# Local attention: which engine writes the 32 keys in front of the next tile's keys

**Trace summary.** One profiled execution on the slowest core, in us unless ns is written; L12 is line 12 of the kernel. 1 busy time (PEld: TensorE's weight loads), 2 busy tenths in 40 slices (PEclk: granted clock), 3 DMA queues, 4 the chain that ended last, 5 costly groups with the idle time before them and its releaser, 6 DMA issues. The chain is left out here.

```text
span 7726.9 us, 223077 instructions
## 1 busy us (share of the span) xinstructions
PE 6234.7 (81%) x85066; PEld 4219.1 (55%) x85066; DVE 4905.8 (63%) x8518; ACT 3502.5 (45%) x5692; POOL 3068.1 (40%) x1935
## 2 busy tenths in 40 slices
PE   7999998638978777758877887788688878877885
PEld 4666665415756555645554555455455545554553
DVE  4888885362134542238875786687578768866885
ACT  4888885213334431014543553455345435534552
POOL 0000000000010001127865784687378648846882
PEclk8999998769988975569999999999899999999998
DMA  4000000000000000012222222222222222222222
GB/s 134 18 18 19 19 19 19 5 0 22 0 8 2 2 2 4 0 42 65 67 67 56 65 67 64 59 67 66 57 65 68 59 64 67 68 64 59 68 66 56
DMA packets 383157, 335.36 MB, mean 43 GB/s; under 512 B 175655, under 2 KB 270026, under 8 KB 381642
## 3 DMA queue, kind: packets, MB, share of 16 engines
q1 hardware_dynamic: 382794, 330.30, 17.0%
HBM read 79.16 MB, written 50.34 MB: 17 GB/s over the span
## 5 line engine op out<-in xcount | busy, mean ns | idle before, releaser
L2251 PE MATMUL loc_p_w<-layer_wqkv,loc_sT 128*128 128x512 f32 x2304 | 1203.3, 632 | 14.5 <-DVE loc_part L2378 13.6
L2575 POOL TENSOR_TENSOR loc_rnorm<-loc_floor,minus_half 128x16 f32<-128x16 f32 x384 | 1117.5, 2910 | 222.0 <-DVE loc_floor L2391 198.6
L2567 POOL TENSOR_TENSOR loc_rot<-loc_rot,loc_part 128x512 f32<-128x512 f32 x768 | 975.2, 1282 | 464.8 <-DVE loc_part L2378 463.4
L2376 DVE TENSOR_TENSOR loc_rot<-loc_p_w,layer_table 128x512 f32<-128x512 f32 x768 | 527.5, 687 | 626.0 <-ACT loc_square L2480 573.8
L496 DVE CUSTOM_DVE_ANT_0 att_biased<-att_p_s,time_bias 128x1024 f32<-128x1024 f32 x512 | 625.6, 1222 | 175.8 <-PE att_p_s L428 99.2
L546 ACT ACTIVATE att_probs<-att_biased,att_least 128x1024 f32<-128x1024 f32 x512 | 590.7, 1154 | 179.9 <-DVE att_least L496 170.5
L2480 ACT ACTIVATE loc_square<-loc_p_w 128x512 f32<-128x512 f32 x768 | 460.1, 599 | 453.4 <-PE loc_p_w L2251 453.4
L437 PE MATMUL att_p_t<-ident,att_probs 128*128 128x128 f32 x4096 | 564.6, 275 | 26.8 <-DVE att_pT L504 14.7
L437 PEld LDWEIGHTS att_p_t<-ident,att_probs 128*128 128x128 f32 x4096 | 468.8, 141 | 168.9 <-issue 59.4
L2251 PEld LDWEIGHTS loc_p_w<-layer_wqkv,loc_sT 128*128 128x128 f32 x2304 | 376.0, 197 | 277.3 <-ACT loc_v L2488 121.5
L2378 DVE TENSOR_TENSOR loc_part<-loc_p_w,layer_table 128x512 f32<-128x512 f32 x768 | 523.1, 681 | 0.0
(11 more groups left out here) (409 smaller groups left out, 12533.3 us busy)
## 6 DMA issues: line engine op xcount, KB each, us to landing
loc_vw<-loc_v SPq DMA_DIRECT2D x3060, 64.0 KB, 2.0
loc_slot<-mirror SPq DMA_DIRECT2D x384, 32.0 KB
mirror<-x_tok SPq DMA_DIRECT2D x192, 64.0 KB
gff_slot<-mirror SPq DMA_DIRECT2D x96, 128.0 KB, 2.4
mirror<-x_tok SPq DMA_DIRECT2D x48, 256.0 KB, 2.3
layer_wqkv<-in_L_ffn_Wqkv SPq DMA_DIRECT2D x7, 1536.0 KB, 8.0
q_terms<-prj_parts SPq DMA_DIRECT2D x24, 384.0 KB, 3.2
att_q<-q_terms SPq DMA_DIRECT2D x64, 144.0 KB
```

The lines of the kernel that those rows point to most:

```text
L2251: pe.matmul(p_w[n % 2][:], sT[:, s, :], wqkv[:, m * CH:(m + 1) * CH], start=True, stop=True).then_inc(s_w, 1)
L2376: dve.tensor_tensor(rot[:, m], x, cos.to_broadcast([P, HH, LOCAL_DH]), ALU.mult)
L2567: pool.tensor_tensor(rot[:, m], rot[:, m], part[:, m], ALU.add).then_inc(s_add, 1)
L2575: pool.tensor_tensor(rnorm[:, half], floor_[:, half], g.minus_half[:, 0:LOCAL_HEADS], ALU.pow).then_inc(s_pow, 1)
```

**Old kernel.**

| What | Value |
|---|---|
| Time, median of 3 runs | 7748.44 us (7725.37 to 7758.1) |
| The profiled execution's own time | 7728.69 us |
| Span of the profile | 7726.9 us |
| Granted TensorE clock, mean over the span | 0.899 of full speed |
| Busy, TensorE matmul | 6234.7 us (81%) |
| Busy, VectorE | 4905.8 us (63%) |
| Busy, ScalarE | 3502.5 us (45%) |
| Busy, GpSimd | 3068.1 us (40%) |

**Computes.**

```python
def local_attention(q, k, v):                 # q, k: normalised, scaled, rotated
    w = WINDOW                                # 32
    nw = n // w
    bq, bk, bv = (t.reshape(b, h, nw, w, d) for t in (q, k, v))
    def look(t):                              # each window sees the one before it, and itself
        p = jnp.pad(t, ((0, 0), (0, 0), (1, 0), (0, 0), (0, 0)))
        return jnp.concatenate([p[:, :, :nw], p[:, :, 1:]], axis=3)
    bk2, bv2 = (look(bk), look(bv))
    mask = (it < jb) | (it > jb + w) | (jb == -1)
    sim = jnp.einsum('bhwie,bhwje->bhwij', bq, bk2) * QK_SCALE
    sim = jnp.where(mask, -jnp.finfo(sim.dtype).max, sim)
    attn = jax.nn.softmax(sim, -1)
    return jnp.einsum('bhwij,bhwje->bhwie', attn, bv2)

for i in range(6):
    x = attn_layer(shift_tokens(x), ...) + x  # projections, local_attention, output projection
    x = ffn_layer(shift_tokens(x), ...) + x
```

**Patch.** ScalarE reads each `p_x` bank of transposed keys twice: once for the tile's own 128 columns, as before, and once more for the last 32 of each pair's 128, which it writes, times `kept`, in front of the columns of the other buffer. It releases the bank after the second. GpSimd's `keys_before` is gone, TensorE waits for `s_kp` at the first tile alone, ScalarE waits for the scores of one tile later than before (`s_s` at `t` and not `t - 1`), and `kept` is one factor for each partition.

```diff
-        self.kept = sb("kept", [P, 3, WINDOW])
+        self.kept = sb("kept", [P, 3])
...
                 def scores(t, s):
                     for b in range(2):
                         pe.wait_ge(s_clean[b], use(b, "QT", t) + 1)
-                    pe.wait_ge(s_kp, t + 1)
+                    if first(t):
+                        pe.wait_ge(s_kp, 1)
...
                 def keep_keys(t, s):
                     if not first(t):
-                        act.wait_ge(s_kp, t)
-                    if not isinstance(t, int) or t > 1:
-                        act.wait_ge(s_s, t - 1)
+                        act.wait_ge(s_s, t)
+                    upcoming = (((t + 1) & 7) + 7) >> 3
+                    keep = kept[:, upcoming:upcoming + 1] if isinstance(t, int) else kept[:, bass.ds(upcoming, 1)]
                     for b in range(2):
-                        clean(b, "KT", t, kT[:, s, 4 * b:4 * b + 4, WINDOW:WINDOW + P])
+                        pairs = slice(4 * b, 4 * b + 4)
+                        act.wait_ge(s_full[b], use(b, "KT", t) + 1)
+                        of = p_x[b][:].rearrange("p (a k) -> p a k", k=P)
+                        act.activation(kT[:, s, pairs, WINDOW:WINDOW + P], of, ACT.Copy)
+                        act.activation(kT[:, 1 - s, pairs, 0:WINDOW], of[:, :, P - WINDOW:P], ACT.Copy, scale=keep).then_inc(s_clean[b], 1)
...
-                def keys_before(t, s):
-                    for b in range(2):
-                        pool.wait_ge(s_clean[b], use(b, "KT", t - 1) + 1)
-                    if not isinstance(t, int) or t > 1:
-                        pool.wait_ge(s_s, t - 1)
-
-                    later = ((t & 7) + 7) >> 3
-                    keep = kept[:, later:later + 1, :] if isinstance(t, int) else kept[:, bass.ds(later, 1), :]
-                    pool.tensor_tensor(kT[:, s, :, 0:WINDOW], kT[:, 1 - s, :, P:P + WINDOW], keep.to_broadcast([P, PAIRS, WINDOW]),
-                                       ALU.mult).then_inc(s_kp, 1)
...
                     if more(t, 1):
                         reciprocal_norms(t + 1, 1)
                         scale_queries(t + 1)
-                        keys_before(t + 1, 1 - s)
```

More of the change, by code:

```diff
@@ L2054, in _ @@
                 pool.memset(zero[:], 0.0).then_inc(s_zero, 1)
-                pool.memset(ly.kept[:, 0, :], 0.0).then_inc(s_kept, 1)
-                pool.memset(ly.kept[:, 1:3, :], 1.0).then_inc(s_kept, 1)
+                pool.memset(ly.kept[:, 0:1], 0.0).then_inc(s_kept, 1)
+                pool.memset(ly.kept[:, 1:3], 1.0).then_inc(s_kept, 1)
                 pool.wait_ge(s_rotary, 32)
```

**After the run.** Run time stayed within half a per cent, up by 0.37%.

The changed kernel takes 7776.67 us (median of 5 runs, 7754.85 to 7778.99) against 7748.44 us on the same chip (5 runs too): a ratio of 1.0037, 95% interval 1.0021 to 1.0052. That is 28 us more, small but real. The profiled execution took 7754.85 us, with a span of 7753.1 us.

The account below looks back on a forecast made before the run. It took the tile as bound by TensorE and ScalarE alternating over two transposition banks. GpSimd's gain of about 0 and a release delay of 0 to 12 us, partly given back, summed to 0 to +10 us: 7750 us, range 7722 to 7790.

Parts of the forecast that it names:

- No gain on GpSimd: GpSimd's copy of the front keys: taking off 0.73 us a tile only lengthens its wait for VectorE; gain about 0.
- The wait less in TensorE's queue: One wait fewer in TensorE's queue may give back some of the 0 to 12 us delay; no size of its own.
- ScalarE has the room: Between keys and queries on ScalarE: two extra reads cost about 0.32 us, which fits into 0.70 us of idle time.
- The release of the second bank: Second transposition bank: released at about 5014.05, not 5013.72, delaying the query turn 0 to 0.06 us a tile.
- the price of the read: ScalarE's extra read of 128 columns: 0.27 us, next activation 0.16 us after its start, so two cost about 0.32 us.
- The ends of the layers: No separate term: a delay of 0 to 0.06 us a tile was taken over 192 tiles, 0 to 12 us.
- The way named for a slower end: Scaled reads don't overlap, costing 0.27 us each or more; query turn slips 0.2 us a tile, 38 us, about 7790 us.
- the forecast of 0 to 10 us: Whole kernel: the sum of the predicted terms, about 0 to +10 us, giving 7750 us.

**Why the prediction was right, and which term was too small.**

**The main cause.** The changed kernel is 28 us (0.37%) slower because ScalarE holds the second transposition bank for both reads before it lets TensorE have it. The bank comes free 1.60 us after the first key read starts, and not after 1.09 us. TensorE needs it after 1.47 us, where the weight load of the fifth of the eight query transposes started before the change; it now starts after 1.65 us. The query turn, those eight transposes, then takes 1.16 us and not 1.04, and an undisturbed tile (one with TensorE at its full clock throughout) 17.354 us and not 17.262. When the two extra activations were moved behind the bank's release, reading the keys just written in SBUF, the tile took 17.263 us and the kernel 1.0007 of the time before (0.9995 to 1.0019).

**The size.** Each layer has 31 intervals between tiles. In the 24 that the loop repeats a tile takes 0.092 us more, 13 us over six layers. In the six written out around it (the first two and the four before the last) the stretch from the start of the key transposes to the start of the mixing, the product with the values, grew by 0.24 us, from 2.73 to 2.96 us, and in the last interval by 0.48 us, from 2.48 to 2.96 us: 1.9 us a layer, 11 us in all. Together that is about 25 of the 28 us, if what TensorE loses in the written-out tiles reaches the next tile in full. Whole intervals are too uneven there to show that: the last takes 12.69 us (undisturbed median) against 11.65 and 11.86 us in two profiles of the kernel before, but also 11.89 and 12.08 us in the kernels without the copy and with both reads behind the release, where nothing was delayed. That unevenness lies in a pause within the scores, told of in the last section.

**No gain on GpSimd: right.** The prediction said that GpSimd's 0.73 us a tile was off the path and would become waiting. With the copy removed and nothing put in its place the kernel took 1.0003 of the time (0.9993 to 1.0013) and an undisturbed tile 17.258 us. The wait less in TensorE's queue, which was to give something back, gave nothing either.

**ScalarE has the room: right.** The prediction set the extra reads against 0.70 us of idle time ahead of the queries. With both reads behind the release ScalarE had 0.12 us of idle time left there, and the tile still took 17.263 us.

**The release of the second bank: right mechanism, wrong size.** The prediction put the release 0.33 us later (0.16 us for the first extra read, the rest for the second) and the delay at 0 to 0.06 us a tile. It was 0.51 us later, and it cost 0.092 us a tile. The 0.18 us between 0.33 and 0.51 are the two reads, each 0.09 us dearer than reckoned. The step that failed is the price of the read. It was taken from a plain read of 128 columns, 0.27 us with the next activation 0.16 us later. The new read takes its factor from SBUF, and it measured 0.36 to 0.38 us, with the next 0.24 us later. With a constant factor it measured 0.27 us with the next 0.15 us later, the bank was free after 1.43 us, and the tile took 17.261 us: had the plain price held, the delay in the loop would have been the forecast one. The kernel as a whole still took 1.0019 of the time (1.0006 to 1.0033), 5 to 25 us more, of which some 4 us are seen at the ends of the layers. The Trainium skill, page "ScalarE: Activation LUTs", section "What ACT_TABLE_LOAD costs", says that each operand of one value per partition adds about 93 ns to an activation; the two runs here differ by 0.09 us, so the trace agrees.

**The ends of the layers: missed.** The prediction read the delay from one tile in the middle of the loop and multiplied it by 192. In the tiles written out around the loop the query turn starts 1.76 us after the key turn and not 1.84 us, so TensorE asks for the banks sooner. In the last tile no projection covers the wait for the first bank, so nearly the whole 0.5 us shows. Key turn and mixing of one last tile, in the second profile of the kernel before, then in the changed kernel:

```profile
4004.82 1.06 PE L2257 MATMUL loc_p_x<-ident,loc_kn 128*128 128x128 f32 x8 [0.40 <-ACT loc_pT L2468]
...
4007.30 1.59 PE L2304 MATMUL loc_p_o<-loc_vw,loc_pT 64*32 64x64 f32 x128
```

```profile
4005.70 1.06 PE L2257 MATMUL loc_p_x<-ident,loc_kn 128*128 128x128 f32 x8 [0.40 <-ACT loc_pT L2469]
...
4008.66 1.60 PE L2305 MATMUL loc_p_o<-loc_vw,loc_pT 64*32 64x64 f32 x128
```

**The way named for a slower end** (both extra reads at their full 0.27 us, 38 us in all) had the right place and the wrong reason: the reads do overlap, and it is the factor that makes each longer. The measured 28 us lie between that and the forecast of 0 to 10 us.

**What to carry to other kernels.**

Before a read is added to a buffer that another engine is about to refill, compare two times on one clock: when the buffer is now released, and when the other engine would take it next. Slack of 0.4 us disappears with two short reads, while the engine that reads may still have idle time. If the second read can be served from the copy that the first one made, release the buffer after the first. Price a new instruction by one with the same kinds of operands, and check the unrolled first and last passes, where less work lies between release and reuse.

**What the runs showed of the hardware.**

- A ScalarE copy of 128x128 f32 from PSUM took 0.272 us with a constant factor and 0.362 us with a factor read from SBUF (medians of 384 each). The same copy with a factor from SBUF, but reading SBUF, took 0.392 us. Each row gives the instructions, their duration in ns (min/median/max) and the starts of the first and the last; constant factor, then the changed kernel, then the reads from SBUF behind the release:

```profile
L2513 ACT ACTIVATE loc_kT<-loc_p_x x384: 270/272/300, 3451.8 to 7572.4; 128x128 f32<-128x128 f32 x192
```

```profile
L2515 ACT ACTIVATE loc_kT<-loc_p_x,layer_kept x384: 361/362/381, 3445.2 to 7586.4; 128x128 f32<-128x128 f32 x192
```

```profile
L2516 ACT ACTIVATE loc_kT<-loc_kT,layer_kept x384: 388/392/403, 3450.8 to 7561.9; 128x128 f32<-128x128 f32 x192
```

- The time that TensorE ran at half clock (1.2 of 2.4 GHz) within the loops moved from 150 to 218 us between six profiles of nearly the same work, and the loops' time moved with it, by 0.4 to 0.5 us for each microsecond (from 3304.8 to 3336.6 us). A single profile of this kernel therefore can't show a difference of 20 us in the whole time; the tiles at full clock can.
- In the last tile of every layer, and in 23 of the 36 second tiles, TensorE pauses for 0.2 to 1.7 us within the scores, in each kernel behind the same matmul (in the last tile the 22nd of 128 in the kernel before, the 26th in the other four). All 59 pauses found in these tiles of the six profiles end 1.1 to 1.6 us after a 16 KB packet of the queue that carries instructions has ended, and these packets took 0.9 to 1.6 us. So they look like a wait for code, but no run here varied it. A pause in a last tile, in the kernel before, then in the changed one (the idle time in brackets):

```profile
6155.02 0.42 PE L2283 MATMUL loc_p_s<-loc_kT,loc_qT 64*32 64x64 f32 x22
...
6156.70 1.29 PE L2283 MATMUL loc_p_s<-loc_kT,loc_qT 64*32 64x64 f32 x106 [1.26 <-issue]
```

```profile
4010.73 0.43 PE L2284 MATMUL loc_p_s<-loc_kT,loc_qT 64*32 64x64 f32 x26
...
4012.79 1.30 PE L2284 MATMUL loc_p_s<-loc_kT,loc_qT 64*32 64x64 f32 x102 [1.62 <-issue]
```
